# Loads of the residual and of the spectra moved and spread over two DMA queues in an eight-core Fourier-convolution kernel

## The chip, the cores and the metric

The kernel runs on the eight cores of one Trainium2 chip. The batch of 16 images is split over them, two images to a core, and the cores exchange nothing. The metric is the device time of the slowest core in microseconds (us), one launch of the whole program. A core has five engines, each with its own stream of instructions: PE (TensorE, matrix products), DVE (VectorE), ACT (ScalarE), POOL (GpSimd) and SP (SyncE, which here only issues transfers). SP, ACT and POOL can each issue DMA transfers on a queue of their own.

## What is computed

For an image x of 32 channels by 128 by 128, two residual blocks follow each other:

```python
x = x + fourier_conv(group_norm(x))   # rfft2, 2 x 32 x 32 low modes mixed over channels by w1, w2, irfft2
x = x + patch_conv(group_norm(x))     # q, k, v by 1x1 and depthwise convs; q and k multiplied as 8x8 FFT
                                      # patches; layer norm over channels; times v; 1x1 projection
```

Group norm has one channel in each group. The Fourier transforms are written as matrix products with constant tables.

## The kernel before

Stage 1 (up to about 42 us in the profile) turns both images of a core into their low Fourier modes. The mixing stage then multiplies these modes with the weights `Wm`, in four chunks. PE makes a chunk (`pe_mix`), ACT and DVE copy the result from the accumulator banks into a buffer `ys0` to `ys3`, and the chunk goes out to a tensor `spectra` in device memory: six transfers of 64 KB from SP and two from POOL for each chunk (`store_spectra`). The store is there to turn the layout; the program reads `spectra` back in another order.

Reading back, `sp_spectra(sp, i)` loads image i's modes into the tiles `Y` and `Y_im`, four transfers of 256 KB: for r = 0 partitions 0 to 63 of both tiles, for r = 1 partitions 64 to 127. DVE joins the two tiles (`dve_join`, line 1336), and PE makes the rows of the inverse transform from the result (`pe_rows`, line 719). ACT copies these (line 1065), and PE makes the columns (`pe_cols`, line 740). DVE adds each block of columns to the residual `x1n` (line 1345), which `sp_x` loads (line 432) as four transfers of 512 KB, each of 32 partitions. Then come the statistics of the second group norm, and DVE and ACT normalise `x1n` in two halves (lines 1394 and 1091), from which the half-precision pair `xh` and `xl` is made (`xl` by DVE line 1402 and POOL line 594). SP copies them into `xs` (line 452), and the patch block starts on PE with line 771.

DVE runs its stream in order, and there the join of image 1 stands between the two halves of the normalisation of image 0:

```python
dve_normal(dve, 0, 0, 1)
dve_join(dve, 1)
dve_normal(dve, 0, 0, 0)
dve_xl(dve, 0, 0)
```

The order of everything is written out by hand, engine by engine, with semaphores. On SP, in the stretch that the change touches, it is: the stores of the four chunks; the loads of two constant tables (`tables_sb`, 480.5 KB, and `small_w_sb`, 144.5 KB); a wait for all 32 stores; the spectra of image 0; a wait for them (`y_in`); the residual of image 0; two of four pieces of `basis` (784 KB each) and the table `T` (2048 KB), which the patch block needs; then, when PE has made the rows of image 0, the spectra of image 1.

Meanwhile PE and ACT fill the table `T` for the patch block from products with `basis` (`pe_taps`, `act_taps`, lines 976 and 1228); eight such fills stand before the rows of image 0.

Of the kernel before, what the change touches and what calls it, by code (L numbers as in the profile page):

```python
# [33 lines left out]
BATCH, C, H, W = 16, 32, 128, 128  # L34
# [10 lines left out]
HL = 4  # L45
# [57 lines left out]
CHUNKS = 4  # L103
QH = M1 // 4 // 2
GRP = 4
K8 = KX // GRP
MIX = 4 * 2 * B
# [12 lines left out]
EARLY_T = 2 * BASIS_FILLS  # L120
T_DVE = [f for f in range(EARLY_T) if f % 2 == 1]
T_ACT = [f for f in range(T_FILLS) if f not in T_DVE]
# [98 lines left out]
def build(nc, x, x_by_row, mix_w, w1x1, taps_qk, toep_v, small_w,  # L221
          fh, gw, tables, basis, tapscale, ident, out):

    spectra = nc.dram_tensor("spectra", [2, 2, 4, 2, B, 2, 2, NPART, KX * C], F32).ap()
    rows_dram = nc.dram_tensor("rows_dram", [P, 4 * BANK], F32).ap()
    ctx = ExitStack()
    with ctx:
        def sem(name):
            return ctx.enter_context(nc.semaphore(name))
# [7 lines left out]
        tables_sb = sb(ctx, "tables_sb", [P, TABLES[-1]])  # L237
        eh_sb, cw_sb, inv_sb, avg4_sb, pair_sb, fold_sb, sign_sb = (tables_sb[:, a:z] for a, z in zip(TABLES, TABLES[1:]))
        small_w_sb = sb(ctx, "small_w_sb", [P, SMALL_W[-1]])
# [10 lines left out]
        Y_im = sb(after_weights, "Y_im", [P, KX, C])  # L250
# [28 lines left out]
        ys = [sb(early, f"ys{n}", [P, 2, NPART, 2, K8, C]) for n in range(2)]  # L279
# [30 lines left out]
        x1n = sb(ctx, "x1n", [P, PIX])  # L310
# [42 lines left out]
        wm_in = [[[sem(f"wm_in{n}{part}{half}") for half in range(2)] for part in range(2)] for n in range(CHUNKS)]  # L353
        bd_zero = sem("bd_zero"); bd_act = sem("bd_act"); bd_dve = sem("bd_dve")
        mixed = sem("mixed"); y_act = sem("y_act"); y_dve = sem("y_dve")
        y_out = sem("y_out"); y_out_pool = sem("y_out_pool"); y_joined = sem("y_joined")


        basis_in = [sem(f"basis_in{n}") for n in range(4)]
# [57 lines left out]
        def settle(eng):  # L417

            eng.wait_ge(consts_in, 16 * NCONST)

        def sp_image(sp, i, k):

            ch = slice(C // XQ * k, C // XQ * (k + 1))
            sp.dma_start(xt[i][:, ch, :], x_by_row[i, :, ch]).then_inc(x_in[i][k], 16)

        def sp_x(sp, b, d):

            if d:
                settle(sp)
                sp.wait_ge(x1c_made, b + d)  # L430
            for hl in range(HL):
                sp.dma_start(x1n[hl * C:(hl + 1) * C, :],
                             x[b + d].rearrange("c (l r) w -> l c (r w)", l=HL)[hl]).then_inc(x1_in, 16)

        def sp_spectra(sp, i):

            if i > 0:
                sp.wait_ge(s1_filled, 4 * i)
                sp.wait_ge(y_joined, 2 * i)
            for r in range(2):  # L440
                for part, dst in enumerate((Y, Y_im)):
                    sp.dma_start(dst[64 * r:64 * r + 64, :, :],
                                 spectra[:, :, :, (r + part) % 2, i, :, :, part].rearrange("j q k h v e -> (j q k) (h v) e")
                                 ).then_inc(y_in, 16)

        def sp_xs(sp, b, d):

# [67 lines left out]
        def store_spectra(eng, n, groups, stored):  # L515


            j, hf = CHUNK[n]
            eng.wait_ge(y_act, 2 * n + 2)
            eng.wait_ge(y_dve, 2 * n + 2)  # L520
            for g in groups:
                for q in range(2):
                    at = 32 * g + MIX * q
                    eng.dma_start(spectra[j, q, :, :, :, hf, :, :, g * K8 * C:(g + 1) * K8 * C
                                          ].rearrange("k r b v p e -> (k r b) (v p) e"),
                                  ys[n][at:at + MIX, :, :, q].rearrange("p v r k c -> p (v r) (k c)")).then_inc(stored, 16)

        @block.sync
        def _(sp):

            sp.dma_start(fh_sb[:, :], fh).then_inc(first_in, 16)
            for i in range(B):
                for k in range(XQ):
                    sp_image(sp, i, k)
            for n in range(CHUNKS - 1):
                load_weights(sp, n)

            sp.wait_ge(s1_turned, 2 * B)
            for part in range(2):
                sp.dma_start(tq[TAPS * part:TAPS * part + TAPS, :], taps_qk).then_inc(small_in, 16)  # L540
            sp.dma_start(tapscale_sb[:, 0:1], tapscale).then_inc(small_in, 16)
            for part in range(3):
                sp.dma_start(wf[part * C:(part + 1) * C, :], w1x1).then_inc(small_in, 16)
            sp.wait_ge(s1_sqsum, B)
            load_weights(sp, CHUNKS - 1)

            sp.wait_ge(s1_col_dft, 2 * B)
            load_basis(sp, 0)
            load_basis(sp, 1)
            for n in range(CHUNKS):  # L550
                store_spectra(sp, n, range(GRP - 1), y_out)
            for dst, src in ((tables_sb, tables), (small_w_sb, small_w)):
                sp.dma_start(dst[:, :], src).then_inc(consts_in, 16)

            sp.wait_ge(y_out, CHUNKS * 2 * (GRP - 1) * 16)
            sp.wait_ge(y_out_pool, CHUNKS * 2 * 16)
            sp_spectra(sp, 0)
            sp.wait_ge(y_in, 64)
            sp_x(sp, 0, 0)

            sp.wait_ge(mixed, 2 * CHUNKS)
            for n in range(2, CHUNKS):
                load_basis(sp, n)
            sp.dma_start(T[:, 2 * C:3 * C, :, :], toep_v.rearrange("p (c t n) -> p c t n", c=C, t=2)).then_inc(toep_in, 16)
            sp_spectra(sp, 1)


            sp.wait_ge(xs_zero, 2)
            sp_xs(sp, 0, 0)

            sp.wait_ge(bt_made, 8)
            sp.dma_start(rows_dram, o_sb[:, 0].rearrange("p c n -> p (c n)")).then_inc(rows_out, 16)
            sp_body(sp, 0, False)
            sp_body(sp, B - 1, True)
# [649 lines left out]
        def act_taps(act, fills):  # L1224

            for f in fills:
                o, i = t_out(act, f)
                nc.scalar.activation(o, i, ACT.Copy, scale=1.0 / (W16 * W16)).then_inc(t_act, 1)

        @block.scalar  # L1230
        def _(act):

            for dst, src in ((gw_sb, gw), (ident_sb, ident)):
                act.dma_start(dst[:, :], src).then_inc(second_in, 16)

            act.wait_ge(ones_set, 3)
            nc.scalar.activation(std_try[:, :], eps_sb[:, :], ACT.Sqrt)
            for i in range(B):
                act_stage1(act, i)
            for n in range(CHUNKS):  # L1240
                if n + 1 < CHUNKS:
                    act_bd(act, n + 1)
                for half in range(2):
                    act_y(act, n, half)
            act_taps(act, [f for f in T_ACT if f < EARLY_T])
            act_rows(act, 0, rows_sb)
            for f in range(8):
                act_x1_square(act, 0, f)
            act_taps(act, range(EARLY_T, EARLY_T + 4))
            act_xh(act, 0, 0, 0)  # L1250
            act_xh(act, 0, 0, 1)
            act_taps(act, range(EARLY_T + 4, T_FILLS))
            act_rows(act, 1, rows_early)
            act.wait_ge(ones_set, 3)
            act.wait_ge(consts_in, 16 * NCONST)
            for r in PW_ACT[0]:
                act_pw(act, 0, 0, 0, r)
            act_body(act, 0, False)
            act_body(act, B - 1, True)
# [381 lines left out]
```

## Time and profile before

| | us |
|---|---|
| median of three runs | 378.58 (377.77 to 378.87) |
| the profiled execution | 377.58 |
| its span, slowest core (core 1) | 375.8 |
| span of the other cores | 369.9 to 375.0 |
| outside the span (377.58 less 375.8) | 1.8 |

The span is the time from the first to the last instruction of the program on a core. All times below that are given as a position, such as "at 93.5", are microseconds from the span's start. PE is busy for 304.0 us of the span (81 per cent), DVE for 169.9, ACT for 174.7, POOL for 45.7. The core's 16 DMA engines move 57.51 MB, of which 56.29 MB go through SP's queue. Idle time of an engine costs only where the chain of work that ends last runs through it.

### The profile page before, as it was taken

The numbers are of one execution on the slowest core, as the hardware profiler recorded it, in microseconds if no ns is written. First come the engines' busy times: TensorE is split into PE (matmuls) and PEld (weight loads), VectorE is DVE, ScalarE is ACT, GpSimd is POOL, SyncE is SP. The second block draws the span as 40 slices with busy tenths as digits, with TensorE's granted clock in tenths as the row PEclk, the third lists the DMA queues.
The fourth block names the chain that finished last, engine by engine and source line by source line (L and its number), as shares of the span: only waits on it lengthen the run. The fifth ranks groups of instructions, "written<-read, shape, count | busy, mean of one in ns | idle before, by whom it ended". The sixth has DMA issues, their size and how long they took to land.

```text
span 375.8 us, 8886 instructions; the slowest of 8 cores (369.9 to 375.8 us)
## 1 busy us (share of the span) xinstructions
PE 304.0 (81%) x3878; PEld 220.4 (59%) x3878; DVE 169.9 (45%) x280; ACT 174.7 (46%) x307; POOL 45.7 (12%) x46
## 2 busy tenths in 40 slices
PE   1989864486579594999959999976699999998894
PEld 2866764386567493665655546544576567654563
DVE  2863322221125643212444366878451258275933
ACT  1573522111327753455744345862536677524531
POOL 4000011110001640000000002515004000002400
PEclk9988867658758576588976999999959999999998
DMA  7999999987899769044960610017965550400026
GB/s 181 280 347 337 338 334 330 270 247 183 188 226 278 150 118 216 36 111 113 203 136 16 171 41 0 3 28 143 186 185 127 124 118 18 112 2 0 3 56 168
DMA packets 29335, 57.51 MB, mean 153 GB/s; under 512 B 4200, under 2 KB 19304, under 8 KB 26216
## 3 DMA queue, kind: packets, MB, share of 16 engines
q1 hardware_dynamic: 28752, 56.29, 57.4%
q8 instruction: 30, 0.49, 0.5%
q0 software_dynamic: 256, 0.52, 0.5%
q10 hardware_dynamic: 288, 0.13, 0.2%
q14 instruction: 9, 0.07, 0.1%
HBM read 34.52 MB, written 7.34 MB: 111 GB/s over the span
## 4 chain that ended last, share of the span: by engine, by line
PE 53%; DMA 20%; SPq 8%; DVE 7%; ACT 5%; issue 5%; POOL 1%; DVEq 0%; ACTq 0%; POOLq 0%
PE bank L781 23%; DMA Wm<-in_mix_w 8%; DMA Y_im<-spectra 6%; PE bank L771 5%; SPq L452 5%; PE bank L677 5%; PE bank L836 3%; DMA xs<-xl 3%; PE bank L873 3%; PE bank L690 2%; PE bank L740 2%; PE bank L845 2%; PE bank L719 2%; DMA xt<-in_x_by_row 2%; POOL xl L594 1%
## 5 line engine op out<-in xcount | busy, mean ns | idle before, releaser
L781 PE MATMUL bank<-xk,T 128*64 128x256 f32 x768 | 100.8, 418 | 2.5 <-ACT xk L1107 1.7
L781 PEld LDWEIGHTS bank<-xk,T 128*64 128x64 f32 x768 | 57.8, 145 | 46.0 <-issue 14.3
L1144 ACT ACTIVATE qks<-bank 64x512 f32<-64x512 f32 x64 | 37.9, 592 | 37.8 <-PE bank L781 37.5
L771 PE MATMUL bank<-w,xs 96*128 96x48 f16 x1088 | 37.5, 195 | 15.0 <-DMA xs<-xl 9.6
L1420 DVE TENSOR_TENSOR qks<-qks 128x512 f32<-128x512 f32 x32 | 20.5, 688 | 57.3 <-DMA qks<-qks 57.3
L771 PEld LDWEIGHTS bank<-w,xs 96*128 96x128 f16 x1088 | 35.4, 104 | 18.6 <-DMA xs<-xl 10.2
L1412 DVE COPY xk<-bank 128x480 f32<-128x480 f32 (+1 forms) x52 | 30.8, 624 | 31.3 <-PE bank L771 29.6
L1107 ACT ACTIVATE xk<-bank 128x480 f32<-128x480 f32 x60 | 32.6, 572 | 22.7 <-PE bank L771 22.2
L951 PE MATMUL bank<-Wm,bd 128*32 128x128 f32 x512 | 22.3, 348 | 14.6 <-issue 8.7
L615 POOL TENSOR_TENSOR o_sb<-o_sb,tmp 128x1024 f32<-128x1024 f32 x5 | 14.6, 2952 | 151.5 <-DVE tmp L1497 151.5
L951 PEld LDWEIGHTS bank<-Wm,bd 128*32 128x32 f32 x512 | 20.1, 142 | 16.4 <-issue 16.2
L719 PE MATMUL bank<-tables_sb,Y 128*32 128x64 f32 x512 | 14.3, 304 | 13.1 <-DVE Y L1336 8.0
L677 PE MATMUL bank<-fh_sb,xt 128*128 128x128 f32 x128 | 18.2, 315 | 7.5 <-DMA xt<-in_x_by_row 7.5
L873 PE MATMUL bank<-tmp,small_w_sb 64*128 64x256 f32 x128 | 18.8, 417 | 4.9 <-DVE x1c L1444 4.4
L677 PEld LDWEIGHTS bank<-fh_sb,xt 128*128 128x128 f32 x128 | 18.0, 230 | 7.5 <-issue 7.5
L719 PEld LDWEIGHTS bank<-tables_sb,Y 128*32 128x32 f32 x512 | 13.4, 180 | 13.8 <-issue 8.8
L1345 DVE SCALAR_TENSOR_TENSOR x1n<-bank,x1n 128x512 f32<-128x512 f32 x16 | 11.0, 690 | 22.2 <-PE bank L740 22.2
L1181 ACT ACTIVATE tmp<-bank 128x512 f32<-128x512 f32 x16 | 9.3, 596 | 22.3 <-PE bank L858 22.3
L740 PE MATMUL bank<-tables_sb,qks 128*128 128x256 f32 x64 | 18.6, 445 | 1.1 <-ACT qks L1065 1.1
L934 PEld LDWEIGHTS bank<-ident_sb 128*128 128x128 f32 x134 | 17.3, 210 | 3.1 <-issue 3.1
L934 PE MATMUL bank<-ident_sb 128*128 128x128 f32 x134 | 18.8, 300 | 0.0
L1125 ACT ACTIVATE o_sb<-o_sb,small_w_sb 128x256 f32<-128x256 f32 x28 | 14.5, 589 | 7.1 <-DVE o_sb L1470 5.7
(103 smaller groups left out, 352.4 us busy)
## 6 DMA issues: line engine op xcount, KB each, us to landing
Wm<-in_mix_w SPq DMA_DIRECT2D x16, 1024.0 KB, 27.8
xt<-in_x_by_row SPq DMA_DIRECT2D x8, 512.0 KB, 11.8
x1n<-in_x SPq DMA_DIRECT2D x8, 512.0 KB, 9.0
qks<-qks SPq DMA_DIRECT2D x64, 64.0 KB, 2.0
qks<-qks SPq DMA_DIRECT2D x32, 128.0 KB, 2.3
out_y<-x1c SPq DMA_DIRECT2D x32, 128.0 KB, 2.3
xs<-xh SPq DMA_DIRECT2D x12, 272.0 KB, 6.1
basis<-in_basis SPq DMA_DIRECT2D x4, 784.0 KB
```

Of the source, the lines that this page charges most:

```text
L677: last = nc.tensor.matmul(bank[f % 4][:, c * P:(c + 1) * P], xt[i][:, 4 * f + c, :], fh_sb[:, :], start=True, stop=True)
L719: last = nc.tensor.matmul(bank[ROW_BANK[f]][32 * s:32 * s + 32, o * 64:(o + 1) * 64], Y[:, :, 8 * f + o], eh_sb[:, s * 64:(s + 1) * 64], s ...
L740: last = nc.tensor.matmul(bank[COL_BANK[f % 2]][:, r * 256:(r + 1) * 256], rows_sb[q // 8][:, q % 8].rearrange("p l o -> p (l o)"), cw_sb[ ...
L771: last = nc.tensor.matmul(bank[PW_BANK[r % 4]][:, k * GC:(k + 1) * GC], xs[:, p, PS * rb:PS * rb + WR, :].rearrange("k r c -> k (r c)"), w ...
L781: last = nc.tensor.matmul(bank[to][64 * e:64 * e + 64, i * NP:(i + 1) * NP], T[:, g * GC + ch, t, :], xk[:, ch, :, t:t + PB].rearrange("p ...
L873: last = nc.tensor.matmul(bank[PJ_BANK[jc % 2][s]][:, 0:NP], projw_sb[half, e * P:(e + 1) * P], tmp[jc % 2][half, :].rearrange("p (j e n) ...
L934: nc.tensor.matmul(bank[to][:, 0:P], ident_sb[:, :], ident_sb[:, :], start=True, stop=True)
L951: last = nc.tensor.matmul(mix_bank(n, half, qp)[32 * g:32 * g + 2 * MIX, k * 4 * C:(k + 1) * 4 * C], bd[n % 2][:, K8 * g + K8 // 2 * half ...
L1107: nc.scalar.activation(o, i, ACT.Copy).then_inc(pw_act, 1)
L1144: last = nc.scalar.activation(dst[e][u % RING][64 * e:64 * e + 64], bank[4 + ty][64 * e:64 * e + 64, :], ACT.Copy)
L1412: nc.vector.tensor_copy(o, i).then_inc(pw_dve, 1)
L1420: last = nc.vector.tensor_tensor(KS[e][u % RING], QQ[e][u % RING], KS[e][u % RING], ALU.mult)
```

## The change

The change has four parts. The two constant tables are issued ahead of the last chunk's stores. The residual of image 0 is issued as soon as the stores of the first three chunks have landed (they now count on a semaphore apart from the last chunk's): the first two quarters on SP behind the last chunk's stores, the other two on ACT. The spectra of image 0 are issued by SP for r = 0 and by ACT for r = 1, each after a wait for the last chunk's stores. Behind the spectra, SP goes straight to `basis` and `T`. The loads for image 1 keep their order.

```diff
+        def load_x1(eng, i, quarters):
+            for hl in quarters:
+                eng.dma_start(x1n[hl * C:(hl + 1) * C, :],
+                              x[i].rearrange("c (l r) w -> l c (r w)", l=HL)[hl]).then_inc(x1_in, 16)
...
+        def load_spectra(eng, i, r):
+            for part, dst in enumerate((Y, Y_im)):
+                eng.dma_start(dst[64 * r:64 * r + 64, :, :],
+                              spectra[:, :, :, (r + part) % 2, i, :, :, part].rearrange("j q k h v e -> (j q k) (h v) e")
+                              ).then_inc(y_in, 16)
+        def spectra_stored(eng):
+            eng.wait_ge(y_out[1], 2 * (GRP - 1) * 16)
+            eng.wait_ge(y_out_pool[1], 2 * 16)
...
             for n in range(CHUNKS):
+                if n == CHUNKS - 1:
+                    for dst, src in ((tables_sb, tables), (small_w_sb, small_w)):
+                        sp.dma_start(dst[:, :], src).then_inc(consts_in, 16)
                 store_spectra(sp, n, range(GRP - 1), y_out)
-            for dst, src in ((tables_sb, tables), (small_w_sb, small_w)):
-                sp.dma_start(dst[:, :], src).then_inc(consts_in, 16)
-
-            sp.wait_ge(y_out, CHUNKS * 2 * (GRP - 1) * 16)
-            sp.wait_ge(y_out_pool, CHUNKS * 2 * 16)
-            sp_spectra(sp, 0)
+
+            sp.wait_ge(y_out[0], (CHUNKS - 1) * 2 * (GRP - 1) * 16)
+            sp.wait_ge(y_out_pool[0], (CHUNKS - 1) * 2 * 16)
+            load_x1(sp, 0, range(HL // 2))
+            spectra_stored(sp)
+            load_spectra(sp, 0, 0)
+
+            sp.wait_ge(mixed, 2 * CHUNKS)
             sp.wait_ge(y_in, 64)
-            sp_x(sp, 0, 0)
-
-            sp.wait_ge(mixed, 2 * CHUNKS)
             for n in range(2, CHUNKS):
                 load_basis(sp, n)
...
-            act_taps(act, [f for f in T_ACT if f < EARLY_T])
+            act.wait_ge(y_out[0], (CHUNKS - 1) * 2 * (GRP - 1) * 16)
+            act.wait_ge(y_out_pool[0], (CHUNKS - 1) * 2 * 16)
+            load_x1(act, 0, range(HL // 2, HL))
+            act_taps(act, [f for f in T_ACT if f < EARLY_T // 2])
+            spectra_stored(act)
+            load_spectra(act, 0, 1)
+            act_taps(act, [f for f in T_ACT if EARLY_T // 2 <= f < EARLY_T])
```

This is SP's stream before, from the third chunk's stores (`ys2`) to the first piece of `basis` behind the mixing stage; in brackets stand the semaphores that an instruction waits for.

```order
L524 DMA spectra<-ys2 16x4x256 x5
L524 DMA spectra<-ys3 16x4x256 [waits y_dve,y_act]
L524 DMA spectra<-ys3 16x4x256 x5
L553 DMA tables_sb<-in_tables 128x961
L553 DMA small_w_sb<-in_small_w 128x289
L442 DMA Y<-spectra 64x1x1024 [waits y_out_pool,y_out]
L442 DMA Y_im<-spectra 64x1x1024
L442 DMA Y<-spectra 64x1x1024
L442 DMA Y_im<-spectra 64x1x1024
L432 DMA x1n<-in_x 32x4096 [waits y_in]
L432 DMA x1n<-in_x 32x4096 x3
L506 DMA basis2<-in_basis 98x4096 [waits mixed]
```

And this is the same stretch of SP's stream with the change.

```order
L529 DMA spectra<-ys2 16x4x256 x5
L558 DMA tables_sb<-in_tables 128x961
L558 DMA small_w_sb<-in_small_w 128x289
L529 DMA spectra<-ys3 16x4x256 [waits y_dve,y_act]
L529 DMA spectra<-ys3 16x4x256 x5
L430 DMA x1n<-in_x 32x4096 [waits y_out_pool0,y_out0]
L430 DMA x1n<-in_x 32x4096
L442 DMA Y<-spectra 64x1x1024 [waits y_out_pool1,y_out1]
L442 DMA Y_im<-spectra 64x1x1024
L511 DMA basis2<-in_basis 98x4096 [waits y_in,mixed]
```

The tables moved up by six stores, two of the residual's four loads stand ahead of the spectra, and `basis` now follows the wait for the spectra directly. ACT's stream with the change, from its last copies of the mixing stage (`ys3`) to the copies of the inverse rows (`qks`), issues the other half of both loads among the fills of `T`; before, the four fills stood there without a transfer.

```order
L1232 COPY ys3<-bank6 128x4x128 [waits mixed]
L430 DMA x1n<-in_x 32x4096 [waits y_out_pool0,y_out0]
L430 DMA x1n<-in_x 32x4096
L1238 ACTIVATE T<-bank1 128x64x8 [waits t_filled]
L1238 ACTIVATE T<-bank3 128x64x8 [waits t_filled]
L442 DMA Y<-spectra 64x1x1024 [waits y_out_pool1,y_out1]
L442 DMA Y_im<-spectra 64x1x1024
L1238 ACTIVATE T<-bank1 128x64x8 [waits t_filled]
L1238 ACTIVATE T<-bank3 128x64x8 [waits t_filled]
L1075 ACTIVATE qks<-bank4 128x8x4x8 [waits s1_filled]
```

So two of ACT's four early fills of `T` now stand behind a wait for the last chunk's stores.

## Rows read from the trace of the kernel before

**Rows 1.** Chain that ended last, core 1: start us, length us, what.

```profile
82.95 3.02 DMA spectra<-ys
87.89 5.62 DMA Y_im<-spectra
99.41 5.13 issue
108.16 17.78 DMA Y_im<-spectra
```

**Rows 2.** Timeline, core 1: start us, us, engine, line, operation, count, [idle before].

```profile
80.17 3.23 SPq L524 DMA_DIRECT2D spectra<-ys  x6
83.44 0.42 SPq L553 DMA_DIRECT2D tables_sb<-in_tables  x1
85.98 0.63 SPq L442 DMA_DIRECT2D Y<-spectra  x1
93.54 2.81 SPq L432 DMA_DIRECT2D x1n<-in_x  x4
106.34 0.54 SPq L442 DMA_DIRECT2D Y<-spectra  x1
121.40 1.39 DVE L1394 TENSOR_SCALAR x1n<-x1n,gst 128x2144 f32<-128x2144 f32 x1
126.05 3.38 DVE L1336 SCALAR_TENSOR_TENSOR Y<-Y_im,tables_sb,Y 128x256 f32<-128x256 f32 x2 [3.25 <-DMA Y_im<-spectra]
134.19 1.25 SPq L452 DMA_DIRECT2D xs<-xl  x2
```

**Rows 3.** Stretches of core 1; last three columns: PE clock, DMA busy share, GB/s.

```profile
56.00:69.00 13.00, 7.11 (x173) 6.33 (x177) 4.17 (x11) 3.00 (x5) 2.03 (x4) 0.67 0.98 332
80.00:84.00 4.00, 3.81 (x67) 3.83 (x68) 0.98 (x3) 1.20 (x2) 1.02 (x2) 0.53 0.87 242
84.00:88.00 4.00, 4.00 (x33) 4.00 (x32) 0.49 (x1) 0.00 (x0) 0.00 (x0) 0.81 0.78 208
88.00:92.00 4.00, 2.78 (x70) 2.63 (x68) 1.38 (x2) 1.19 (x2) 0.51 (x2) 0.81 1.00 231
92.00:94.00 2.00, 0.00 (x0) 0.00 (x0) 0.39 (x1) 0.00 (x0) 0.00 (x0) 0.80 0.08 18
100.00:104.00 4.00, 0.00 (x0) 0.00 (x0) 0.00 (x0) 0.33 (x1) 0.00 (x0) 0.81 0.97 205
117.00:119.00 2.00, 1.60 (x35) 1.28 (x33) 0.91 (x4) 1.40 (x5) 0.00 (x0) 0.81 0.96 406
```

**Rows 4.** Residual of image 1, issues on SP from 177 to 180.

```profile
L432 SPq DMA_DIRECT2D x1n<-in_x x4: 418/466/822, 177.4 to 178.9; - x4
DMA to landing us min/median/max: 5.9/8.8/11.9
```

**Rows 5.** Stores issued on SP from 66.8 to 78.5, the third chunk's last.

```profile
L524 SPq DMA_DIRECT2D spectra<-ys x8: 429/738/3669, 66.8 to 78.5; - x8
DMA to landing us min/median/max: 4.6/6.9/14.1
```

**Rows 6.** Stores of the first chunks: issued on SP from 56.5; on POOL at 58.

```profile
DMA to landing us min/median/max: 19.5/20.4/21.6
...
DMA to landing us min/median/max: 6.1/6.8/7.4
```

**Rows 7.** Last chunk's stores on POOL, issued at 80.6 and 81.2.

```profile
DMA to landing us min/median/max: 2.7/3.4/4.1
```

**Rows 8.** Timeline of core 0.

```profile
122.07 1.39 DVE L1394 TENSOR_SCALAR x1n<-x1n,gst 128x2144 f32<-128x2144 f32 x1
...
131.94 1.28 SPq L452 DMA_DIRECT2D xs<-xl  x2
```

**Rows 9.** Waits of PE by line; page, DMA queue of kind instruction (packets, MB).

```profile
PE bank L951 <- issue: 8.7, 3, 4.9
...
q8 instruction: 30, 0.49, 0.5%
```

More of the change, by code:

```diff
@@ L355, in build @@
         mixed = sem("mixed"); y_act = sem("y_act"); y_dve = sem("y_dve")
-        y_out = sem("y_out"); y_out_pool = sem("y_out_pool"); y_joined = sem("y_joined")
+        y_out = [sem(f"y_out{k}") for k in range(2)]
+        y_out_pool = [sem(f"y_out_pool{k}") for k in range(2)]; y_joined = sem("y_joined")
         basis_in = [sem(f"basis_in{n}") for n in range(4)]
@@ L424, in sp_image @@
             sp.dma_start(xt[i][:, ch, :], x_by_row[i, :, ch]).then_inc(x_in[i][k], 16)
+        def load_x1(eng, i, quarters):
+            for hl in quarters:
+                eng.dma_start(x1n[hl * C:(hl + 1) * C, :],
+                              x[i].rearrange("c (l r) w -> l c (r w)", l=HL)[hl]).then_inc(x1_in, 16)
         def sp_x(sp, b, d):
[L428 to L444, printed above, removed]
+            settle(sp)
+            sp.wait_ge(x1c_made, b + d)
+            load_x1(sp, b + d, range(HL))
+        def load_spectra(eng, i, r):
[6 more added lines that the diff above has]
+            eng.wait_ge(y_out_pool[1], 2 * 16)
         def sp_xs(sp, b, d):
@@ L525, in store_spectra @@
                                           ].rearrange("k r b v p e -> (k r b) (v p) e"),
-                                  ys[n][at:at + MIX, :, :, q].rearrange("p v r k c -> p (v r) (k c)")).then_inc(stored, 16)
+                                  ys[n][at:at + MIX, :, :, q].rearrange("p v r k c -> p (v r) (k c)")).then_inc(stored[n == CHUNKS - 1], 16)
         @block.sync
@@ L564, in _ @@
             sp.dma_start(T[:, 2 * C:3 * C, :, :], toep_v.rearrange("p (c t n) -> p c t n", c=C, t=2)).then_inc(toep_in, 16)
-            sp_spectra(sp, 1)
+            sp.wait_ge(s1_filled, 4)
+            sp.wait_ge(y_joined, 2)
+            for r in range(2):
+                load_spectra(sp, 1, r)
             sp.wait_ge(xs_zero, 2)
```

## The prediction

> **What bounds the kernel now.** I read the chain that ended last first, then the timeline along it, then the DMA engines in stretches. The chain shows what the end waits for between 80 and 134: the last chunk's stores, whose last takes 3.0 us to land, then the spectra of image 0, whose last load takes 5.6, then PE's rows with a hole of 5.13 us in which PE waits for nothing that the profile names, then the spectra of image 1, 17.8 us from issue to landing [rows 1]. The timeline gives the times: spectra issued at 85.98, all landed when SP goes on at 93.54, spectra of image 1 issued at 106.34; DVE ends its first half of the normalisation at 122.8, idles 3.25 us for these spectra, joins them from 126.05, and SP gets `xl` at 134.19 [rows 2]. The stretches show why the loads are slow: the DMA engines are 87, 78 and 100 per cent busy in 80 to 84, 84 to 88 and 88 to 92, and full again from 100 [rows 3]. So this part is bound by bytes in a queue, and what is put in front of what decides.
>
> **Tables ahead of the last chunk's stores.** SP issues the third chunk's last store at 78.5 [rows 5] and the last chunk's first at 80.17 [rows 2]. The two table issues (0.4 us each by the row at 83.44) fit between: nothing on SP. Behind the stores, 0.64 MB stood ahead of the spectra before and stand there after. Cost taken: 0. If SP had no gap there, it would be 0.9 us.
>
> **The residual ahead of the spectra.** SP's queue is served in order: stores put there at 56.5 to 60.6 took 19.5 to 21.6 us behind earlier loads, while POOL's, issued at 58, landed in 6.1 to 7.4 [rows 6]. Now each of the two queues holds a half of the residual (1.05 MB) and behind it a half of the spectra (0.52 MB). So `y_in`, which came at 93.54, must wait for 2.10 MB that came after it before. What that costs is not shown for two queues; I bound it by rates.
>
> - Upper: four residual loads alone on SP's queue move 205 GB/s with the engines 97 per cent busy in 100 to 104 [rows 3]; for image 1 the first landed at 183.3 and the last at 190.8, so 1.57 MB in 7.5 us, 210 GB/s [rows 4]. 2.10 MB at 205 are 10.2 us. Against this stand the idle shares, 0.13 and 0.22 of 4 us each, 1.4 us, which the new load can fill. +8.8 us.
> - Lower: loads over all 128 partitions run at 332 GB/s for 13 us from 56 to 69 [rows 3]. A residual load covers 32 partitions, a spectra load 64 (231 GB/s at full share, 88 to 92 [rows 3]). The change puts partitions 0 to 63 on SP and 64 to 127 on ACT; if the two together run like a load over 128, the residual takes 6.3 us and the spectra 3.2 instead of 4.5: 6.3 - 1.4 - 1.4 = +3.5 us.
> - Taken: the halves lie side by side only in part. ACT's quarters can go when the third chunk has landed, at 78.5 + 4.6 = 83.1 [rows 5]; SP's stand behind the tables and six stores. I let one third of the 3.15 MB run alone at 205 (5.1 us) and two thirds at 332 (6.3 us): 11.4 us where the spectra took 4.5, less the 1.4 of idle room: **+5.5 us**.
>
> The Trainium skill has rules for both ends. "DMA: Bandwidth & Descriptors", section "Issuing engines are not separate DMA queues", says that transfers from several issuing engines share the same 16 DMA engines, so that this saves issue time alone. By that rule the sum has the upper price, 8.8. "SBUF — State Buffer", section "Door 1: The DMA port swizzle", says that bandwidth goes by the SBUF ports that the partitions reach, that 0 to 63 reach 8 of 16, no more than 0 to 31, and that 64 to 127 reach the other 8. [...] The trace agrees with the second for single loads (205 and 231 GB/s against 332), and no run here yet shows two halves at once.
>
> The last chunk's stores are slowed too, because ACT's quarters now run beside them: POOL's stores took 6.1 to 7.4 us beside heavy traffic [rows 6] and 2.7 to 4.1 at the end of the mixing stage [rows 7]. The spectra are then issued some 4 us later than 85.98. I add nothing, because the engines work on the residual meanwhile, and those bytes are counted.
>
> **ACT's waits.** Behind ACT's first wait (until 83.1) stand two issues and two fills of `T`, behind the second the other two fills. ACT did nothing from 84 to 88 and 1.19 us from 88 to 92 [rows 3], and its next work needs rows of image 0. Cost 0; without that cover it would be the 1.2 us of two fills.
>
> **What comes back behind `y_in`.** SP issues `basis` and `T` at once, and the residual's 2.10 MB no longer stand between `y_in` and the spectra of image 1. Before, residual, pieces and table (2.10 + 1.61 + 2.10 MB) were queued from 93.5 and the spectra of image 1 landed at 125.94. Without the residual's 10.2 us they would land some 22 us behind `y_in`, and the first half of the normalisation ends 122.8 - 93.5 = 29.3 us behind it: DVE no longer waits. How much that is worth, core 0 shows, which did not wait: from the start of that half to SP's issue of `xl` it took 131.94 - 122.07 = 9.9 us [rows 8], core 1 took 134.19 - 121.40 = 12.8 [rows 2]. **-2.9 us.** It is less than the 3.25 us of the wait plus the longer join, because POOL then works on `xl` at the same time.
>
> **PE's hole in the rows.** The 5.13 us at 99.41 [rows 1] fall into heavy DMA traffic, and the program's instructions come by DMA too (30 packets) [rows 9]. With the change the traffic at this place is `basis` and `T` instead of the residual, queued equally soon behind `y_in`. PE's three holes in the mixing stage, under the loads of `Wm`, sum to 8.7 us, the longest 4.9 [rows 9], so another load makes them as well. I keep it: 0, with -5.1 as the other end.
>
> **Sum.** 377.58 (span 375.8 and 1.8 around it) + 5.5 - 2.9 = 380.2 us. The profiled execution is 1.0 us under the median of 378.58; with that, **381.2 us**. Behind `xl` everything shifts as one: the patch block hangs on `xs` alone.
>
> **The rivals.** A change within 0.3 per cent, 1.1 us, is about what a measurement of this kernel can't tell from none.
>
> - *Both halves truly side by side* (0.20): +3.5 - 2.9, so 378.2 and with the offset 379.2, no change. For it speaks 406 GB/s in 117 to 119 [rows 3], when `T` (all partitions) and the first spectra of image 1 ran together; against it that ACT's half starts while SP's queue still holds tables and stores. [...]
> - *No gain from the second queue* (0.15): +8.8 - 2.9, so 383.5 and 384.5 with the offset. For it speaks that one set of engines was 97 per cent busy at 205 GB/s. By the first rule of the Trainium skill above ("DMA: Bandwidth & Descriptors") this would be the outcome.
> - *PE's hole closes* (0.21), the other side, faster: if only the residual's transfers cause it, 381.2 - 5.1 = 376.1. It decides as soon as the hole is under 1.3 us, since 3.8 us must go to be below 377.4. For it speaks that 2.10 of 5.81 MB behind `y_in` are gone; against it the holes of the mixing stage.
> - *The likeliest* (0.44): 379.8 to 383.5 by itself.
>
> **Chances and range.** The likeliest and the second rival are slower (0.59). The first is no change but for 0.03; the third is faster but for 0.03: same 0.20, faster 0.21. The range reaches from the third rival (376.1) to the second with a third of the regained 2.9 us lost (385.5), which leaves about a tenth out on each side.
>
> **What would show it.** `y_in` in the chain near 99 instead of 93.5; the DMA engines full without a dip from 80 until then, at clearly more than 205 GB/s if the halves overlap; the last chunk's stores landing later than 85.97; DVE without a wait at the join of image 1; PE's hole about 5 us long and now under `basis`. I would be wrong if `y_in` came before 97, if the hole shrank, or if the wait for the spectra of image 1 stayed.

## The result, and the profile after

The changed kernel takes 381.76 us (median, 381.06 to 383.04), the kernel before 378.58 (377.77 to 378.87). The ratio is 1.0093, 95% interval 1.0059 to 1.0127: slower by 0.9 per cent, 381.2 having been forecast. The profiled execution of the changed kernel is its median, with a span of 380.0 us on core 1. Line numbers have moved by up to 16: 529 stores, 558 tables, 430 residual, 442 spectra, 729 rows, 750 columns, 1352 join, 1410 normalisation, 457 `xs`.

First the chain that ended last, on core 1 (start us, length us, what), against [rows 1].

```profile
80.21 1.20 SPq L558
81.45 0.44 SPq L558
...
84.39 4.79 DMA spectra<-ys
...
90.17 11.70 DMA Y_im<-spectra
...
102.59 5.39 PE bank L729 x200
107.98 3.81 issue
111.79 1.78 PE bank L729 x43
...
114.67 11.07 PE bank L750 x32
```

The spectra of image 0 hold the chain for 11.70 us instead of 5.62, PE's hole has shrunk from 5.13 to 3.81, and the spectra of image 1 have gone from the chain. The timeline of core 1 gives the times that stand in [rows 2] for before:

```profile
86.12 0.80 SPq L430 DMA_DIRECT2D x1n<-in_x  x2
86.13 0.84 ACTq L430 DMA_DIRECT2D x1n<-in_x  x2
...
89.20 0.63 SPq L442 DMA_DIRECT2D Y<-spectra  x1
...
101.95 0.81 SPq L511 DMA_DIRECT2D basis<-in_basis  x2
...
129.57 1.39 DVE L1410 TENSOR_SCALAR x1n<-x1n,gst 128x2144 f32<-128x2144 f32 x1
...
130.88 1.41 DVE L1352 SCALAR_TENSOR_TENSOR Y<-Y_im,tables_sb,Y 128x256 f32<-128x256 f32 x2
...
139.31 1.26 SPq L457 DMA_DIRECT2D xs<-xl  x2
```

`y_in` comes at 101.9 instead of 93.5. The join of image 1 at 130.88 has no idle time in front of it any more, and from the first half of the normalisation to SP's issue of `xl` it now takes 139.31 - 129.57 = 9.74 us instead of 12.79.

Last the stretches of core 1, against [rows 3] (the last three columns are PE's granted clock, the DMA engines' busy share and GB/s):

```profile
84.00:86.00 2.00, 2.00 (x18) 2.00 (x17) 0.09 (x1) 0.00 (x0) 0.00 (x0) 0.81 0.97 320
86.00:88.00 2.00, 2.00 (x18) 2.00 (x17) 0.00 (x0) 0.98 (x2) 0.00 (x0) 0.81 0.42 131
88.00:96.00 8.00, 2.37 (x67) 2.22 (x65) 1.39 (x2) 1.19 (x3) 0.51 (x2) 0.71 1.03 259
...
108.00:112.00 4.00, 0.21 (x8) 0.21 (x12) 0.00 (x0) 0.86 (x2) 0.00 (x0) 0.69 1.09 272
114.00:120.00 6.00, 5.33 (x13) 4.26 (x14) 1.40 (x4) 2.06 (x6) 0.00 (x0) 0.50 0.97 270
```

The two halves together move 259 GB/s on this core (241 as the mean of the eight cores, 212 to 259), between the 205 and the 332 of the prediction's two bounds, and from 86 to 88 the engines are only 42 per cent busy, since the residual's loads, issued at 86.12, have hardly begun.

Added up for core 1, after less before: start of the rows +8.34; rows with their hole -1.10 (10.95 against 12.05); columns, up to the start of the normalisation, +0.92; normalisation to `xl` -3.05; together +5.11, and `xl` is issued 139.31 - 134.19 = 5.12 later. What follows takes 0.9 less (0.6 of it between `xl` and the patch step, 3.60 against 4.21), which leaves the +4.2 us of the span.

The table gives the marks of all runs as means over the eight cores of one profiled execution each (`y_in`: start of the first join; norm: start of the first half of the normalisation of image 0; patch: start of PE's line 771 of before). The experiments ran on other chips than the first pair, so their marks compare within about 1.5 us (`y_in` is made by the same loads in the changed kernel and in runs 6, 7, 11 and 12, and lies between 99.8 and 101.4), and verdicts go by the ratios, each against the kernel before on the same chip.

| run | ratio (95%) | y_in | hole | norm | xl | patch |
|---|---|---|---|---|---|---|
| before | 1 | 92.9 | 5.65 | 121.4 | 132.6 | 136.2 |
| changed | 1.0093 (1.0059-1.0127) | 100.3 | 3.97 | 127.3 | 137.0 | 140.5 |
| 1 residual behind | 1.0013 (0.9984-1.0042) | 95.7 | 4.53 | 122.7 | 132.4 | 135.9 |
| 2 tables behind | 1.0117 (1.0082-1.0153) | 100.4 | 4.38 | 127.1 | 136.8 | 140.3 |
| 3 one queue | 1.0165 (1.0134-1.0195) | 102.2 | 4.42 | 129.0 | 138.8 | 142.2 |
| 4 mixed quarters | 1.0124 (1.0089-1.0159) | 100.9 | 4.06 | 127.7 | 137.4 | 140.9 |
| 5 split only | 1.0002 (0.9983-1.0021) | 93.9 | 5.42 | 122.6 | 133.9 | 137.5 |
| 6 rows quiet | 1.0071 (1.0043-1.0099) | 99.8 | 0 | 119.9 | 135.4 | 140.7 |
| 7 quiet, spectra first | 1.0038 (1.0019-1.0058) | 100.1 | 0 | 122.5 | 133.0 | 137.8 |
| 8 before, spectra first | 1.0000 (0.9980-1.0020) | 93.5 | 5.39 | 122.2 | 132.3 | 136.9 |
| 9 residual late | 0.9990 (0.9973-1.0007) | 92.9 | 0 | 123.5 | 133.3 | 137.5 |
| 10 T last | 0.9950 (0.9926-0.9974) | 93.5 | 5.55 | 121.8 | 131.5 | 135.0 |
| 11 quiet, T last | 0.9989 (0.9963-1.0014) | 99.9 | 0 | 120.5 | 131.4 | 136.0 |
| 12 quiet, basis first | 0.9934 (0.9908-0.9960) | 101.4 | 0 | 121.9 | 132.3 | 135.7 |

### The profile page after: what moved, and what is told of

Its sections match the earlier page's. It is cut to its first block, busy times and chain, and to the rows that moved or that the text cites. A ratio compares the mean times of both kernels' runs of the same rounds, so it can differ in the third digit from the quotient of the medians.

```text
span 380.0 us, 8890 instructions; the slowest of 8 cores (373.6 to 380.0 us)
## 1 busy us (share of the span) xinstructions
PE 305.2 (80%) x3878; PEld 219.9 (58%) x3878; DVE 169.8 (45%) x280; ACT 173.8 (46%) x307; POOL 45.3 (12%) x46
## 4 chain that ended last, share of the span: by engine, by line
PE 58%; SPq 12%; DMA 9%; ACT 6%; issue 6%; DVE 5%; POOL 3%; ACTq 0%; DVEq 0%; POOLq 0%
PE bank L791 23%; SPq L529 7%; PE bank L781 5%; SPq L457 5%; PE bank L750 5%; PE bank L687 4%; PE bank L846 3%; PE bank L883 3%; DMA xs<-xl 3%; DMA Y_im<-spectra 3%; PE bank L961 3%; POOL xl L604 3%; PE bank L700 2%; DMA xt<-in_x_by_row 2%; PE bank L729 2%
## 5 line engine op out<-in xcount | busy, mean ns | idle before, releaser
L729 PE MATMUL bank<-tables_sb,Y 128*32 128x64 f32 x512 | 13.4, 284 | 16.4 <-DVE Y L1352 12.5
L883 PE MATMUL bank<-tmp,small_w_sb 64*128 64x256 f32 x128 | 21.6, 467 | 3.5 <-DVE x1c L1460 3.0
L687 PE MATMUL bank<-fh_sb,xt 128*128 128x128 f32 x128 | 17.0, 299 | 8.6 <-DMA xt<-in_x_by_row 8.6
L729 PEld LDWEIGHTS bank<-tables_sb,Y 128*32 128x32 f32 x512 | 12.8, 189 | 16.9 <-issue 16.5
L687 PEld LDWEIGHTS bank<-fh_sb,xt 128*128 128x128 f32 x128 | 16.6, 214 | 8.8 <-issue 8.8
L750 PE MATMUL bank<-tables_sb,qks 128*128 128x256 f32 x64 | 19.6, 463 | 1.1 <-ACT qks L1075 1.1
L1460 DVE TENSOR_TENSOR x1c<-bank,x1c 128x256 f32<-128x256 f32 x32 | 11.9, 418 | 15.0 <-PE bank L883 14.9
```

The costliest lines, as they stand in the source:

```text
L687: last = nc.tensor.matmul(bank[f % 4][:, c * P:(c + 1) * P], xt[i][:, 4 * f + c, :], fh_sb[:, :], start=True, stop=True)
L729: last = nc.tensor.matmul(bank[ROW_BANK[f]][32 * s:32 * s + 32, o * 64:(o + 1) * 64], Y[:, :, 8 * f + o], eh_sb[:, s * 64:(s + 1) * 64], s ...
L750: last = nc.tensor.matmul(bank[COL_BANK[f % 2]][:, r * 256:(r + 1) * 256], rows_sb[q // 8][:, q % 8].rearrange("p l o -> p (l o)"), cw_sb[ ...
L883: last = nc.tensor.matmul(bank[PJ_BANK[jc % 2][s]][:, 0:NP], projw_sb[half, e * P:(e + 1) * P], tmp[jc % 2][half, :].rearrange("p (j e n) ...
```

## The experiments

### What makes y_in late: runs 1 to 5

**Run 1, the residual behind the spectra.** On SP, and in the same way on ACT:

```diff
-            load_x1(sp, 0, range(HL // 2))
             spectra_stored(sp)
             load_spectra(sp, 0, 0)
+            load_x1(sp, 0, range(HL // 2))
```

> Edit: the changed kernel with each half of the residual queued right behind its half of the spectra instead of ahead of it; tables and the split of the spectra over two queues stay. Theory (the residual's bytes ahead of the spectra are the cost): the spectra are issued near 87 and all landed near 92.5 on core 1 instead of 101.96, the two halves together at 250 to 330 GB/s; the rows start 9 us earlier. Some of it is lost again at the join of image 1, because 2.10 MB stand between y_in and its spectra once more. Time 375 to 378 us. Rival (the split on two queues or the tables made the kernel slower, the residual's place did not): y_in near 100 and 380 to 382 us.

The ratio is 1.0013, so the residual's place is worth 0.8 of the 0.9 per cent. The 375 to 378 us that was expected, a ratio of 0.991 to 0.998, was not reached: `y_in` came at 95.7 (96.5 on core 1) and not at 92.5. The stretches of core 1 show two reasons:

```profile
86.00:90.00 4.00, 2.35 (x69) 2.22 (x67) 1.38 (x2) 0.50 (x2) 0.51 (x2) 1.00 0.08 18
90.00:96.00 6.00, 0.00 (x0) 0.00 (x0) 0.00 (x0) 1.08 (x2) 0.00 (x0) 0.51 0.99 244
```

With the tables gone ahead, nothing is left to move while the last stores land and the spectra start (18 GB/s). Then, from 90 to 96, 1.46 MB are moved and the 1.05 MB of the spectra are still not all there: loads that stand behind them in the same queues take part of the rate.

**Run 2, the tables back behind the last chunk's stores.**

```diff
-                if n == CHUNKS - 1:
-                    for dst, src in ((tables_sb, tables), (small_w_sb, small_w)):
-                        sp.dma_start(dst[:, :], src).then_inc(consts_in, 16)
                 store_spectra(sp, n, range(GRP - 1), y_out)
+            for dst, src in ((tables_sb, tables), (small_w_sb, small_w)):
+                sp.dma_start(dst[:, :], src).then_inc(consts_in, 16)
```

> Edit: the changed kernel with the two table loads put back behind the last chunk's stores. Theory (in the changed kernel the tables' two issues delay SP's last six stores by 1 us, and their transfers delay the third chunk's last store from 83.1 to 86.1, on which the residual's issue waits): the last six stores are issued from 81.0 on instead of 81.99, the residual goes out before 85 instead of at 86.12, y_in comes 1 to 2 us earlier than in the changed kernel, 380 to 381 us. Rival (the tables' place costs nothing, as I had put it in the prediction): y_in within 0.5 us of the changed kernel's and 381.8 us.

My theory fell. The timeline of core 1:

```profile
83.43 0.83 SPq L430 DMA_DIRECT2D x1n<-in_x  x2
84.88 0.63 SPq L442 DMA_DIRECT2D Y<-spectra  x1
...
102.15 0.80 SPq L511 DMA_DIRECT2D basis<-in_basis  x2
```

The residual was issued at 83.3 (by ACT; 83.4 by SP) instead of 86.1, as expected, and yet `y_in` came at 102.1; the mean is 100.4 and the ratio 1.0117, not below that of the changed kernel. What is moved until `y_in` is the same, only in another order. The 1.6 us of table issues in the chain after cost nothing; an item in the chain is not a price.

**Run 3, one queue.**

```diff
-            load_x1(sp, 0, range(HL // 2))
+            load_x1(sp, 0, range(HL))
             spectra_stored(sp)
-            load_spectra(sp, 0, 0)
+            for r in range(2):
+                load_spectra(sp, 0, r)
```

> Edit: the changed kernel with all of the residual and then all of the spectra of image 0 on SP's queue; ACT issues no load. Theory (the second queue adds rate, since single loads of 32 and 64 partitions ran at 205 and 231 GB/s and the two halves together at 250 to 280): 3.15 MB at 205 to 231 GB/s are 13.6 to 15.4 us instead of 11.2 to 12.6, y_in 2 to 3 us later than in the changed kernel, near 104 on core 1, 383.5 to 385 us. Rival (a second queue adds nothing to the rate): y_in near 102 and 381.8 us, with the stretches from 88 on at the same 250 to 280 GB/s. By the Trainium skill, page DMA: Bandwidth & Descriptors, section Issuing engines are not separate DMA queues, the rival would hold.

The ratio is 1.0165. From the residual's first issue to the spectra's last landing it takes 17.33 us (mean of eight cores, 16.5 to 18.5) against 15.73 (14.9 to 16.8) in the changed kernel, and 15.54 (15.1 to 16.2) in run 6, which makes `y_in` by the changed kernel's loads and ran on the chip of run 3. The stretch of core 1, against the 259 GB/s above:

```profile
88.00:96.00 8.00, 0.00 (x0) 0.00 (x0) 0.00 (x0) 0.00 (x0) 0.00 (x0) 0.57 1.00 209
```

Core 1 shows more of a difference than most: as means of the eight cores, 88 to 96 has 212 GB/s (199 to 227) here and 241 in the changed kernel. So the second queue, as the change uses it, gives 1.6 to 1.8 us, with engines that are full either way.

**Run 4, the quarters dealt out in turn.**

```diff
-            load_x1(sp, 0, range(HL // 2))
+            load_x1(sp, 0, range(0, HL, 2))
...
-            load_x1(act, 0, range(HL // 2, HL))
+            load_x1(act, 0, range(1, HL, 2))
```

> Edit: the changed kernel with the residual's quarters dealt out in turn: SP loads the first and third, ACT the second and fourth, so that at a time both queues fill partitions 0 to 63 and then both 64 to 127; the spectra stay as they are. Theory (the second queue gains because the two queues reach different halves of the partitions): the gain is lost while the residual runs, 205 to 220 GB/s instead of 250 to 280, y_in 1.5 to 2 us later than in the changed kernel, ratio 1.013 to 1.018, like the run on one queue. Rival (any second queue adds rate): 250 to 280 GB/s, ratio 1.007 to 1.012. [...]

From the first issue to the last landing it takes 16.75 us (16.0 to 17.5), between one queue and two halves, and the ratio, 1.0124, overlaps both. The rate while the residual runs says more. Core 1 of this run, and below it of run 11, which makes `y_in` by the changed kernel's loads and ran on the same chip:

```profile
88.00:96.00 8.00, 0.89 (x31) 0.77 (x27) 1.38 (x2) 1.08 (x2) 0.00 (x0) 0.75 1.08 227
88.00:96.00 8.00, 3.22 (x73) 3.07 (x71) 1.38 (x2) 1.20 (x2) 0.00 (x0) 0.71 0.95 239
```

As means of the eight cores it is 212 GB/s (198 to 227) in run 4, no more than on one queue, and 243 (231 to 252) in run 11, where issue to landing took 15.47 us (14.9 to 15.8). So the theory held for the residual: a second queue that fills the same half of the partitions adds no rate, and the gain comes from filling the two halves at once. Why the time still lies 0.6 us under that of one queue stays open.

**Run 5, the spectra on two queues and nothing else** (in the kernel before, `sp_spectra(act, 0, range(1, 2))` issued on ACT once all stores have landed).

> Edit: the kernel before with the spectra of image 0 on two queues, half on SP and half on ACT, and nothing else. Theory (two queues add rate, 214 against 255 GB/s in the changed kernel and its one-queue form): 1.05 MB in 4.1 instead of 4.9 us, y_in 0.5 to 1 us earlier, ratio 0.997 to 1.000. Rival (the split itself makes the spectra slower, as they took 4.8 to 8.0 us from issue when the residual was behind them on both queues): y_in later than before, ratio over 1.003.

The ratio is 1.0002. The spectra take 7.59 us from first issue to last landing, 7.76 in the kernel before. For the spectra alone the second queue is worth nothing that can be measured; the change's split paid only together with the residual.

### What makes PE's hole: run 6

**Run 6, no load beside the rows.** SP waits for the last rows ahead of `basis` and `T`:

```diff
             sp.wait_ge(y_in, 64)
+            sp.wait_ge(s1_filled, 4)
             for n in range(2, CHUNKS):
                 load_basis(sp, n)
...
-            sp.wait_ge(s1_filled, 4)
```

> Edit: the changed kernel in which SP waits for the last rows of image 0 before it issues basis and T (the wait stood between T and the spectra of image 1 before), so no load runs beside PE's rows. Theory (PE's hole in the rows comes from DMA traffic beside them): the hole of 3.81 us goes below 0.5 us, the rows end 3.3 to 3.8 us earlier, the spectra of image 1 still land before the join needs them, 378 us. Rival (the hole is there whatever the load beside it): hole 3.5 to 5 us and 381.5 to 383 us.

The hole is gone on all eight cores, and the columns are faster too. Core 1, timeline:

```profile
99.43 6.80 PE L729 MATMUL bank<-tables_sb,Y 128*32 128x64 f32 x256 [12.15 <-DVE Y L1352]
107.36 7.84 PE L750 MATMUL bank<-tables_sb,qks 128*128 128x256 f32 x32 [1.13 <-ACT qks L1075]
119.01 1.39 DVE L1410 TENSOR_SCALAR x1n<-x1n,gst 128x2144 f32<-128x2144 f32 x1
126.98 1.41 DVE L1352 SCALAR_TENSOR_TENSOR Y<-Y_im,tables_sb,Y 128x256 f32<-128x256 f32 x2 [6.58 <-DMA Y_im<-spectra]
```

All 256 products run in one piece. The columns take 7.84 us instead of 11.05. The stretches of core 1 give PE's clock (third column from the end):

```profile
99.00:106.00 7.00, 6.57 (x256) 6.60 (x256) 1.21 (x2) 3.17 (x6) 0.00 (x0) 0.56 0.02 5
106.00:112.00 6.00, 4.86 (x30) 3.62 (x26) 2.71 (x7) 3.19 (x8) 0.00 (x0) 1.00 0.76 208
```

After rows without a pause the granted clock is 1.00, the upper level of 2.4 GHz, all through the columns; in the changed kernel it is 0.69 around the hole and 0.50 from 114 to 120, the lower level of 1.2 GHz, and 0.64 as a mean of the columns. Not all of the 3.2 us belongs to the pause, as the clock granted from 84 to 88 on this core of the changed kernel was 0.81 and not 1.00: in run 7, whose rows are quiet too, the columns of this core had 0.81 throughout and took 8.87 us, 2.2 less than in the changed kernel. This goes with the pause in all runs but run 9, where the columns wait for the residual: behind a hole they took 9.2 to 11.1 us on every core, without one 7.84 at 1.00 or 8.86 to 8.87 at 0.81. That the pause itself brings the lower clock is argued from this, as no run has the pause without the loads. The transfers show what PE waits for. Its instructions come in packets of the queue of kind instruction; the changed kernel, core 1, in 104 to 108.5 has none of them, and in 108.5 to 109.5 it has one:

```profile
q1 hardware_dynamic: 29, 0.25, 99.7%
q8 instruction: 1, 0.02, 7.4%
```

In run 6 one is moved from 101 to 102, in the middle of the rows:

```profile
q8 instruction: 1, 0.02, 7.1%
```

On the eight cores this packet was moved 5.6 to 6.9 us behind PE's entry into the block of 256 instructions ahead of the hole in the kernel before, 4.2 to 5.3 in the changed one, and 0.1 to 0.8 with quiet rows. The hole is a late packet, held up by the loads beside it. The Trainium skill, "Runtime: NRT & Kernel Launch", section "Instruction fetch mechanics", says that the sequencer fetches blocks of 256 instructions by DMA while it executes, and that crossing into the next block is mostly hidden. The trace agrees on the block: the hole stands behind the 201st product of the rows on every core, and in the kernel before every pause of PE of over 2 us that has no named releaser, on all eight cores, stands at one of five places of PE's stream of products, weight loads and waits, namely here, 1537, 1280 and 1024 records ahead of it and 2304 behind it, which are multiples of 256 but for one record. It differs on the cost: 3.0 to 6.4 us over all runs with loads beside the rows, hidden only where no load stood beside it. The last of the five places, near 194 us on core 1, holds a pause of 3.1 to 4.3 us in every run, and no run removed it.

Yet the ratio is 1.0071, hardly below the 1.0093 of the changed kernel, and the intervals overlap. The spectra of image 1 now stood behind `basis` and `T`, both issued later, and DVE waited 6.4 to 9.4 us at the join.

### Where that gain went: runs 7 to 12

**Run 7, quiet rows, then the spectra of image 1, then basis, then T.**

```diff
             sp.wait_ge(s1_filled, 4)
+            sp.wait_ge(y_joined, 2)
+            for r in range(2):
+                load_spectra(sp, 1, r)
             for n in range(2, CHUNKS):
                 load_basis(sp, n)
```

> Edit: the changed kernel in which SP, behind y_in, waits for the last rows of image 0 and then issues the spectra of image 1, then basis, then T (before, basis and T stood ahead of that wait and of these spectra). Theory (quiet rows close PE's hole, and the 6 to 9 us that DVE then waited at the join in the last run came from basis and T being ahead of the spectra): no hole; the spectra of image 1 are issued near 107 and landed by 114; DVE does not wait at the join; SP's issue of xl falls from 135.4 (mean of the cores with quiet rows alone) to about 129; 373 us, ratio to before 0.985 to 0.993. Rival (basis behind the spectra comes too late for PE's fills ahead of the normalisation's sums): PE waits 3 us or more for basis and the ratio stays over 0.997.

The join waits no more, but the rival holds: `basis` is late, by 2.28 us on core 1 where the rival had 3 or more. PE, POOL and SP on core 1:

```profile
122.23 1.89 PE L986 MATMUL bank<-tq,basis 98*128 98x64 f16 x32 [2.28 <-DMA basis<-in_basis]
...
129.41 1.40 POOL L652 MEMSET xs<- 96x408 f16 x1 [3.55 <-PE bank L986]
131.44 5.04 SPq L457 DMA_DIRECT2D xs<-xh  x6
```

PE's fills wait for `basis`; POOL may clear `xs` only when these fills are done; and SP's first `xs` load waits for the clearing. It goes out 4.97 us behind the start of the normalisation (mean), where the kernel before needs 2.63. Ratio 1.0038.

**Run 8, the kernel before with only the spectra of image 1 put ahead of basis and T.**

```diff
+            sp_spectra(sp, 1)
             for n in range(2, CHUNKS):
                 load_basis(sp, n)
...
-            sp_spectra(sp, 1)
```

> Edit: the kernel before with one thing moved: the spectra of image 1 go out ahead of basis and T, as soon as the rows of image 0 are done. The residual alone is then loaded beside these rows. Theory (any long load beside the rows makes the hole, the residual too): hole 4 to 5 us as before, the columns again about 10 us, the spectra of image 1 landed near 113 and no wait at the join, which gives the 2.9 us of the join: 373.5 us, ratio 0.990 to 0.994. Rival (basis and T make the hole, the residual does not): hole below 1.5 us, columns near 8 us, 367 to 370 us, ratio 0.975 to 0.983.

The residual alone makes the hole as well (5.39 us), as the theory said. The join waits no more, but the first `xs` load again comes late, 4.54 us, and the ratio is 1.0000 where 0.990 to 0.994 was expected.

**Run 9, the residual held back until half of the rows are done** (run 8, and in it ahead of the residual, now half on SP and half on ACT, `wait_ge(s1_filled, 2)`).

> Edit: the run with the spectra of image 1 ahead of basis and T, with the residual held back too until half of the rows of image 0 are done, and then loaded on two queues, a half each from SP and ACT. Theory (the hole comes from loads beside the rows' first part, where PE's next instructions are fetched): no hole, rows end near 100.5, the first columns wait for the residual until about 107, the normalisation starts near 117 instead of 121, xl near 127: 369 to 371 us, ratio 0.980 to 0.986. Rival (loads beside the second half make the hole as well): hole 3 to 5 us, ratio 0.988 to 0.994.

There is no hole, as the theory said: the packet comes 0.1 to 0.4 us behind PE's entry, before the loads begin. But nothing is moved beside the rows, and the columns then wait for the residual. Core 1:

```profile
94.00:98.00 4.00, 4.00 (x176) 4.00 (x172) 0.42 (x1) 1.08 (x2) 0.00 (x0) 0.62 0.02 4
98.00:110.00 12.00, 4.45 (x97) 3.59 (x91) 0.00 (x0) 2.88 (x6) 0.00 (x0) 0.73 0.99 227
```

At 227 GB/s and with the spectra of image 1 beside it, the residual lands at 110.2. The normalisation starts no earlier, and the ratio is 0.999 where 0.980 to 0.986 was expected.

**Run 10, run 8 with T behind all `xs` loads** (one line, the load of `T`, moved behind `sp_xs(sp, 0, 0)`).

> Edit: the kernel before with two loads moved on SP's queue: basis goes behind the spectra of image 1, and T behind all the loads of xs. Theory (in the run that moved basis and T behind these spectra the gain at the join was lost because T's 2.10 MB then ran beside the loads of xs: PE began the pointwise step 4.3 to 5.0 us behind SP's issue of xl, against 3.4 in most cores of the kernel before): no wait at the join, pointwise step 3.4 us behind xl, the hole stays, 1 to 2.5 us faster than before, ratio 0.993 to 0.997. Rival (the join's wait was worth nothing, since the chain goes through the first half of the normalisation): ratio 0.998 to 1.002.

The ratio is 0.9950, faster as expected, but not for the reason given. Core 0 of run 8:

```profile
126.60 0.44 POOL L642 MEMSET xs<- 96x408 f16 x1 [4.49 <-PE bank L976]
...
127.66 5.11 SPq L452 DMA_DIRECT2D xs<-xh  x6
132.81 2.45 SPq L452 DMA_DIRECT2D xs<-xl  x2
...
137.77 1.59 PE L771 MATMUL bank<-w,xs 96*128 96x48 f16 x50 [1.38 <-DMA xs<-xl]
```

Core 0 of run 10:

```profile
123.39 0.43 POOL L642 MEMSET xs<- 96x408 f16 x1 [1.71 <-PE bank L976]
...
124.45 5.62 SPq L452 DMA_DIRECT2D xs<-xh  x6
131.66 1.28 SPq L452 DMA_DIRECT2D xs<-xl  x2
...
135.08 1.59 PE L771 MATMUL bank<-w,xs 96*128 96x48 f16 x50 [2.16 <-DMA xs<-xl]
```

In run 8 `T` landed on this core at 127.5, before the first `xs` load was issued, and on the other cores from 0.1 us ahead of that to 1.4 us behind it. What it held up was the second `basis` load, beside which it ran, and so PE's fills and the clearing. In run 9, where the clearing was on time, `T` landed 1.0 to 1.7 us behind the first issue of `xs`, and from `xl` to the patch step it took 4.25 us against 3.43 in run 10; that `T` made this difference is likely, but not shown by itself.

**Run 11, quiet rows, one basis load, the spectra of image 1, the other basis load, `xs`, T last.**

```diff
             sp.wait_ge(s1_filled, 4)
             sp.wait_ge(y_joined, 2)
+            load_basis(sp, 2)
             for r in range(2):
                 load_spectra(sp, 1, r)
+            load_basis(sp, 3)
```

> Edit: the changed kernel in which SP waits for the last rows of image 0 behind y_in, then issues one basis load, the spectra of image 1, the other basis load, all loads of xs, and T last. Theory (the quiet rows are worth the hole and faster columns, and what the last runs lost again was basis coming 2 us late for PE and T running beside xs): no hole, columns under 9 us, normalisation 4 us behind them, pointwise step 3.4 us behind xl, near 133.5 instead of 137 us; 2 to 5 us faster than the kernel before in spite of y_in at 100, ratio 0.986 to 0.995. Rival (the time of the slowest core is set by how late its y_in is): ratio 0.998 to 1.004.

The ratio is 0.9989, the rival's number, but on core 1 the cause is the second `basis` load once more:

```profile
122.57 1.39 DVE L1410 TENSOR_SCALAR x1n<-x1n,gst 128x2144 f32<-128x2144 f32 x1
...
125.00 3.59 PE L986 MATMUL bank<-tq,basis 98*128 98x64 f16 x64 [2.96 <-DMA basis<-in_basis]
...
128.66 0.43 POOL L652 MEMSET xs<- 96x408 f16 x1 [6.33 <-PE bank L986]
129.72 5.11 SPq L457 DMA_DIRECT2D xs<-xh  x6
```

**Run 12, run 11 with both basis loads ahead of the spectra** (`load_basis(sp, 3)` moved up behind `load_basis(sp, 2)`).

> Edit: the last run with quiet rows and T last, with both basis loads ahead of the spectra of image 1 instead of one on each side. Theory (that run lost its gain because the second basis load came late: PE's last fills from it hold up the clearing of xs, and SP's first xs load went out 4.6 to 7.2 us behind the start of the normalisation where the run with T last and noisy rows has 2.5 to 3.0): first xs load 2.7 us behind the normalisation's start, the spectra landed by 119 so that the join waits under 1 us, pointwise step near 133.5 on the average core; 1.5 to 4 us faster than the kernel before, ratio 0.989 to 0.996. Rival (the slowest core is set by its late y_in, whatever follows): ratio 0.997 to 1.001, as in the last run.

The ratio is 0.9934. Core 1:

```profile
121.67 1.39 DVE L1410 TENSOR_SCALAR x1n<-x1n,gst 128x2144 f32<-128x2144 f32 x1
123.30 0.43 POOL L652 MEMSET xs<- 96x408 f16 x1 [1.88 <-PE bank L986]
...
124.36 5.47 SPq L457 DMA_DIRECT2D xs<-xh  x6
```

The first `xs` load is out 2.59 us behind the start of the normalisation (mean; 5.36 in run 11), which was the theory. `y_in` was 1.5 us later in this execution than in run 11, so the patch step starts at 135.7 and not at 133.5. Runs 12 and 10 beat both kernels; their intervals overlap, so which of the two is faster is open. Run 12 still has the residual ahead of the spectra; no run joins its order to that of run 1.

## Why the prediction was right, and where not

**The residual ahead of the spectra** was mis-sized: +5.5 us predicted, +8.35 measured on core 1, +7.3 as a mean. Of the mean, 0.7 us was gained because the first load starts at 84.43 instead of 85.11, and 15.73 - 7.76 = 7.97 us was lost on 2.10 MB more, 263 GB/s. I had put 1.4 us of idle room and 6.9 us. "Two thirds at 332" failed: from 88 to 96 the cores moved 241 GB/s on the mean. So did the idle room, as a dip came at 86 to 88, where the prediction said there would be none. The residual was issued at 86.1 on core 1 and not at 83.1, but by run 2 that alone costs nothing.

The lower bound, both halves at the full 332, is refuted for this kernel. The upper bound, one queue's rate, is not what the change got either (212 GB/s in run 3 against 241), but the price measured lies nearer to its 8.8 than to the 5.5 taken. Where there is one queue indeed, in run 3, the bound is good: 1.0165 times 378.58 is 384.8 us, and the second rival had 384.5. The Trainium skill's rule in "DMA: Bandwidth & Descriptors", that further issuing engines save issue time alone, holds in the rate of run 4 and in run 5, and is off by 1.6 us in the changed kernel against run 3. The Trainium skill's rule in "SBUF — State Buffer", section "Door 1: The DMA port swizzle", that bandwidth goes by the ports that the partitions reach, agrees with run 4 (212 GB/s with both queues in one half); the step from there to 332 for two loads at once was mine, and it failed.

**The tables at nothing** held (run 2), though the row of the trace that I took for it, a free gap on SP, was not there: on core 1 the two issues took 1.6 us and stand in the chain.

**The last stores late, not added:** 89.2 instead of 85.97, and inside the term above. **ACT's waits at nothing** held: the last of its early fills of `T` ends 10 us ahead of `y_in`.

**The join, -2.9 us,** held on core 1 with -3.05. Taken as a mean over the cores it is -1.5, since core 0, from which the number came, and others had waited less or not at all.

**The hole at nothing** was half right. It stayed and its reason was right, any long load beside the rows (runs 6 and 8), but it shrank by 1.3 us, 1.7 as a mean: with the residual out of the way the packet comes 4.2 to 5.3 us late and no longer 5.6 to 6.9. The prediction named a shrinking hole as a sign that it was wrong, and in that step it was. What the third rival, that the hole closes, would have gained is not shown: in run 6 the normalisation began at 119.9 instead of 127.3 (means), but the edit that closed the hole also put off the loads that DVE then waited for.

**The sum.** On core 1 the misses were +2.85 at `y_in`, -0.15 at the join, -1.1 in the rows with the hole, +0.9 in the columns (10.13 us at a granted clock of 0.70 before, 11.05 at 0.64 after) and -0.9 behind `xl`, where the prediction had everything shift as one: +1.6 together, so the profiled span grew by 4.2 and not by 2.6. The 1.0 us that was added for the profiled execution of before covers most of it in the medians. The direction followed from the mechanism; that 381.2 came so close to 381.76 is in part luck, as terms cancelled.

## What to carry to other kernels

In a stretch that is bound by a queue of loads, write down for each load when its first user needs it, and issue them in that order: here the residual was needed last and was put first, which run 1 took back, and run 12 gained on run 11 by moving one `basis` load up to its due time. When a wait is removed, follow what the moved transfers hold up next, through PE's fills and POOL's clearing too, before the gain is counted. A gap of PE that no wait explains, at the same instruction on every core and a multiple of 256 instructions from the next such gap, may be its own instructions waiting behind data: keep long loads away from that place.

## What the runs showed of the hardware that was not expected

A packet of PE's instructions that was moved 0.1 to 0.8 us behind PE's entry into the block ahead when no load stood beside it came 3.5 to 7.1 us behind it beside loads. With the pause went slower columns: 11.05 us at a mean granted clock of 0.64 on core 1 of the changed kernel, against 8.87 at 0.81 (run 7) and 7.84 at 1.00 (run 6) with quiet rows. Two queues that filled different halves of the partitions raised the rate of loads over 32 partitions with the engines already full, from 212 to 241 GB/s as means of the cores, while two queues in the same half stayed at 212 (run 4), and the spectra by themselves took the same time on one queue and on two (7.76 and 7.59 us). And loads queued behind urgent ones delayed these, though they were issued later (run 1).
